# Residual rows loaded behind the last expert weights, and a new order of ScalarE's steps in the expert loop

## The chip, the cores and the metric

The kernel runs on one core of a Trainium2 chip. The metric is the device time of one execution in microseconds (us). Five engines work side by side, each with its own list of instructions: TensorE (PE in the rows; its weight loads are PEld), VectorE (DVE), ScalarE (ACT), GpSimd (POOL) and SyncE (SP, which here only issues DMAs). They are ordered by semaphores alone: an instruction adds to a semaphore when it has ended, another engine waits until the semaphore has reached a value. A wait holds up everything behind it on its own engine.

## What is computed

A small vision tower in float32: 16 images of 128x128 are cut into 64 patches each, and with one class token per image there are N = 16 x 65 = 1040 token rows of 128 numbers. Two layers follow. Only the last part of the second one matters here, a mixture of 64 experts of which each token takes two:

```
h     = _ln(x, ln1_g, ln1_b)
vals, idx = top_k(softmax(h @ Wr @ codebook.T / TEMP), 2);  w = vals / sum(vals)
eh    = silu(einsum('td,edf->tef', h, W1) + b1)        # d = 128, f = 512
eo    = einsum('tef,efd->ted', eh, W2) + b2
hmoe  = einsum('te,ted->td', combine, eo) + shared      # combine holds w
f     = silu(_ln(hmoe, ffln_g, ffln_b) @ Wf1 + bf1) @ Wf2 + bf2
return x + hmoe + f
```

The x of the last line is the residual row, the bf2 of the line before it the bias that this case is about.

## The kernel before

The tokens' rows, once per chosen expert (2080 rows), are sorted by expert into blocks of up to 128 rows (CAP). Here there are 48 blocks, in 6 trips of U = 8. Each has its own load of 512 KB of weights (W1 and W2 of its expert) into one of eight slots, ring[0] to ring[7].

Ahead of the loop GpSimd gathers the normalised rows from DRAM in 17 chunks (line 1877), TensorE transposes them (turn, line 798), and VectorE scales them into xTs (take, line 1637). One block b then goes as follows:

- TensorE, first(b), line 804: 4 groups of matmuls, W1 by the rows of the block, into PSUM bank b % 4 (RING = 4).
- VectorE, biased(b), line 1643: adds b1 and writes hpre.
- ScalarE, squash(b), line 1153: SiLU of hpre into hs. It adds one to hss.
- TensorE, second(b), line 811: 4 matmuls with W2, two blocks later: its order is first(b), second(b-2), first(b+1), second(b-1). It adds one to y_ps. In the trace each float32 matmul is two records, so that first and second have 8 records each.
- ScalarE, leave(b), line 1149: copies the output from PSUM into ysb, 8 slots deep. It adds one to ysbs. In the loop an index column is copied ahead of it (line 1172).
- GpSimd, scatter(b), line 1882: an indirect DMA that writes the 128 output rows to moe_out_rows in DRAM. It waits for ysbs and for the scatter four blocks back (semaphores yr_out0 to yr_out3).
- SP loads the weights of block b+8 (line 412) once second(b) has ended.

The first 16 blocks (PEEL x U) are written out, with other work between them; the rest runs in a hardware loop on each engine. GpSimd can't scatter before its table is decoded, around block 9, so it is behind at first and catches up. To be allowed to overwrite ysb and the index column, ScalarE waits in the loop for the scatter eight blocks back (yr_out, line 1171).

The residual rows were written to DRAM before (residual_rows) in the order of images. They are read back as resg, 8 groups of 128 rows and one of 16 (NG = 9), by two DMAs on SP's queue (lines 421 and 423, semaphore rr_in). VectorE adds bf2 to them in the function extra, three operations at blocks 12, 13 and 14 (lines 1671 to 1675, semaphore resb).

Behind the loop TensorE multiplies the combine weights by b2 (line 865), VectorE adds that to base2 (line 1704), and SP and ScalarE load the scattered rows as soon as all scatters have landed (lines 441 and 1191). The tail then runs in four parts of 1, 2, 3 and 3 groups (TAIL): combine (line 1715) and moments on VectorE, normalise on ScalarE (line 1198), transposes, Wf1 and Wf2 on TensorE (lines 883, 894 and 906). GpSimd adds base2 to resg, having waited for resb (line 1898), and VectorE's finish (line 1751) adds Wf2's product. Until the rows are there TensorE runs filler matmuls (keep_warm, line 457), whose results nobody reads.

## Time and profile before

| | us |
|---|---|
| median of 3 runs | 284.35 |
| lowest, highest | 284.28, 285.11 |
| the profiled execution | 287.19 |
| its span | 285.3 |

| engine | busy us | share of the span |
|---|---|---|
| TensorE, matmuls | 254.7 | 89% |
| TensorE, weight loads | 215.4 | 75% |
| VectorE | 169.3 | 59% |
| GpSimd | 131.7 | 46% |
| ScalarE | 130.2 | 46% |

Times in the rows count from the start of the span. The expert part takes the stretch from about 145 to 251 us, the tail the rest. The rows give the start of an instruction, how long it took, its engine, line and operation, what it wrote and read, and in brackets how long the engine had been idle ahead of it and what ended that ("<-ACT R L1149" is ScalarE's instruction of line 1149; "<-issue" is nothing that the profile shows).

### The profile page before, as it was taken

How to read it: one execution, taken by the hardware profiler on the slowest of the kernel's cores; microseconds unless marked ns; L12 is line 12 of the kernel's file. 1: busy time of each engine (PE TensorE's matmuls, PEld its weight loads, DVE VectorE, ACT ScalarE, POOL GpSimd, SP SyncE). 2: the span in 40 equal slices, each digit the busy share in tenths (PEclk: the TensorE clock that was granted, in tenths of full speed). 3: DMA queues.
4: the chain of work that ended last, by engine and by line, in shares of the span. 5: the costliest groups of instructions: out<-in, count | busy, mean ns of one | idle time of the engine just before them, and what ended most of it. 6: DMA issues, size and time to landing. Idle time of an engine off the chain costs nothing.

```text
span 285.3 us, 5531 instructions
## 1 busy us (share of the span) xinstructions
PE 254.7 (89%) x1665; PEld 215.4 (75%) x1667; DVE 169.3 (59%) x464; ACT 130.2 (46%) x330; POOL 131.7 (46%) x150
## 2 busy tenths in 40 slices
PE   8968877769899979978886999999999999996895
PEld 8946555557788854565565998999999999984774
DVE  2577798258496466897973596843333333148810
ACT  5241976853245451453311374444444444504552
POOL 0006940877997000158046662766666555511200
PEclk9997999998799999997796699999999999999799
DMA  7860000000000000011768777788989994031001
GB/s 258 294 250 1 0 1 0 0 2 1 0 0 2 0 2 1 0 34 49 233 223 284 246 230 267 240 286 295 317 299 328 311 315 158 20 112 50 9 20 47
DMA packets 17502, 36.99 MB, mean 130 GB/s; under 512 B 2879, under 2 KB 9414, under 8 KB 17226
## 3 DMA queue, kind: packets, MB, share of 16 engines
q1 hardware_dynamic: 13706, 32.99, 34.6%
q0 software_dynamic: 2080, 2.15, 2.5%
q10 hardware_dynamic: 1696, 1.61, 1.7%
q8 instruction: 10, 0.16, 0.2%
q14 instruction: 10, 0.08, 0.1%
HBM read 34.06 MB, written 4.74 MB: 136 GB/s over the span
## 4 chain that ended last, share of the span: by engine, by line
PE 67%; DVE 15%; ACT 8%; DMA 4%; issue 3%; POOL 2%; DVEq 0%; POOLq 0%; ACTq 0%
PE PS L811 15%; PE PS L804 15%; PE PS L457 5%; PE PS L906 3%; PE PS L602 3%; PE PS L614 2%; PE PS L894 2%; DMA R<-moe_rows,tabd 2%; PE PS L671 1%; PE PS L485 1%; PE PS L683 1%; PE PS L678 1%; PE PS L468 1%; PE PS L685 1%; PE PS L631 1%
## 5 line engine op out<-in xcount | busy, mean ns | idle before, releaser
L1643 DVE TENSOR_TENSOR R<-PS,b1blk 128x512 f32<-128x512 f32 x48 | 33.1, 690 | 41.7 <-PE PS L804 39.1
L804 PE MATMUL PS<-R 128*128 x384 | 54.0, 286 | 1.7 <-issue 1.7
L1153 ACT ACTIVATE R<-R 128x512 f32<-128x512 f32 x48 | 30.2, 630 | 53.0 <-DVE R L1643 53.0
L811 PE MATMUL PS<-R 128*128 128x128 f32 x384 | 51.4, 279 | 0.0
L804 PEld LDWEIGHTS PS<-R 128*128 128x128 f32 x384 | 49.3, 201 | 2.8 <-issue 2.7
L811 PEld LDWEIGHTS PS<-R 128*128 128x128 f32 x384 | 47.7, 196 | 0.0
L1882 POOL DMA_INDIRECT moe_out_rows<-R,ixs x32 | 31.4, 981 | 20.4 <-ACT R L1149 13.9
L1877 POOL DMA_INDIRECT R<-moe_rows,tabd x17 | 17.1, 1008 | 18.0 <-DVE tabd L1620 11.2
L457 PE MATMUL PS<-cst 128*128 128x256 f32 x82 | 22.9, 421 | 0.0
L1882 POOL DMA_INDIRECT moe_out_rows<-R,tabp x16 | 16.3, 1016 | 12.9 <-DVE tabp L1655 6.6
L1849 POOL TENSOR_TENSOR R<-R 128x1024 f32<-128x1024 f32 x8 | 20.5, 2604 | 0.1
L457 PEld LDWEIGHTS PS<-cst 128*128 128x128 f32 x82 | 16.9, 215 | 2.7 <-issue 0.4
L1796 POOL TENSOR_TENSOR R<-cst,R 128x1088 f32<-128x1088 f32 x2 | 4.0, 2012 | 23.1 <-DVE R L1281 23.1
L1149 ACT ACTIVATE R<-PS 128x128 f32<-128x128 f32 x48 | 12.4, 258 | 0.9 <-PE PS L811 0.9
L1326 DVE TENSOR_TENSOR RF<-PS,RF 128x260 f32<-128x260 f32 x12 | 5.1, 428 | 10.4 <-ACT RF L974 10.4
L1053 ACT ACTIVATE R<-PS,small 128x256 f32<-128x256 f32 x16 | 6.7, 470 | 9.9 <-PE PS L602 9.9
L894 PE MATMUL PS<-RF 128*128 128x128 f32 (+3 forms) x32 | 9.1, 435 | 2.0 <-ACT RF L1207 2.0
L906 PE MATMUL PS<-RF,R 128*128 128x128 f32 (+1 forms) x72 | 10.7, 295 | 0.1
L906 PEld LDWEIGHTS PS<-RF,R 128*128 128x128 f32 (+1 forms) x72 | 9.6, 193 | 1.5 <-ACT R L1213 0.6
L1902 POOL TENSOR_TENSOR R<-R 128x256 f32<-128x256 f32 (+3 forms) x5 | 3.3, 672 | 15.7 <-DVE R L1715 15.7
L1861 POOL TENSOR_SCALAR R<-R,lnv 65x128 f32<-65x128 f32 x4 | 2.9, 733 | 16.5 <-ACT R L1072 11.8
L1637 DVE TENSOR_SCALAR R<-PS,small 128x128 f32<-128x128 f32 (+1 forms) x17 | 6.7, 397 | 5.8 <-PE PS L798 5.6
(355 smaller groups left out, 511.6 us busy)
## 6 DMA issues: line engine op xcount, KB each, us to landing
R<-in_experts_w SPq DMA_DIRECT2D x48, 512.0 KB, 4.8
R<-in_L_ffn_W SPq DMA_DIRECT2D x2, 1024.0 KB, 6.1
R<-in_patches SPq DMA_DIRECT2D x2, 512.0 KB, 5.9
cst<-in_constants SPq DMA_DIRECT2D x1, 725.0 KB, 8.5
moe_rows<-R SPq DMA_DIRECT2D x1, 520.0 KB
residual_rows<-R SPq DMA_DIRECT2D x1, 520.0 KB
R<-in_tok_weights ACTq DMA_DIRECT2D x1, 512.0 KB, 4.2
RF<-in_L_ffn_Wf SPq DMA_DIRECT2D x2, 256.0 KB, 3.6
```

Source lines behind the costliest of these rows:

```text
L457: mm(PS[:, bank, at:at + width], src[:, 0:128], src[:, 0:width], start=True, stop=True)
L602: last = mm(PS[:, e % 2, c * SL:(c + 1) * SL], w1a[:, e, c * 128:(c + 1) * 128], exT[:, e].rearrange("p b k -> p (b k)"), start=True, stop ...
L804: last = mm(PS[:, j % RING, c * CAP:(c + 1) * CAP], ring[j][:, c * 128:(c + 1) * 128], xTs[:, bass.ds(begin, CAP)], start=True, stop=True)
L811: last = mm(PS[:, 4 + j % RING, 128:256], hs[:, j % RING, c * CAP:(c + 1) * CAP], ring[j][:, F1 + c * D:F1 + (c + 1) * D], start=c == 0, s ...
L894: mm(PS[:, 2 + f, 0:cols_c.stop - cols_c.start], wf1[:, f * 128:(f + 1) * 128], ff[:, cols_c], start=True, stop=True)\
L906: last = mm(PS[0:rows(g), 6 + c % 2, at], fs[:, f, gc(g)], wf2[:, f, :], start=f == 0, stop=f == 3)
L1149: nc.scalar.activation(to[:, j, :], PS[:, 4 + j % RING, 128:256], ACT.Copy).then_inc(s["ysbs"], 1)
L1153: nc.scalar.activation(hs[:, j % RING, :], hpre[:, j % RING, :], ACT.Silu).then_inc(s["hss"], 1)
L1643: v.tensor_tensor(hpre[:, j % RING, :].rearrange("p (c q) -> p c q", c=4), PS[:, j % RING, :].rearrange("p (c q) -> p c q", c=4), bias, AL ...
L1849: p.tensor_tensor(prod[:, PB * q_:PB * q_ + PB, :], spread(uf[:, q_, :], 1, PB), vf[:, 0:PB, :], ALU.mult)\
L1877: pool.indirect_dma_start(out=xg[0:n, c, :], out_offset=None, in_=xrow_dram, in_offset=bass.IndirectOffsetOnAxis(ap=tabd[0:n, c:c + 1], ax ...
L1882: pool.indirect_dma_start(out=yrow_dram, out_offset=bass.IndirectOffsetOnAxis(ap=index, axis=0), in_=rows_from[:, j, :], in_offset=None, b ...
```

## The change

Three things are done:

- SP issues the two loads of the residual rows behind the loads of all weights, and no longer between those of block 7 and block 8.
- VectorE adds the bias behind the expert loop, in two operations (8 groups at once, then the 16 rows) in place of three; the extra function loses its steps for blocks 12 to 14.
- In ScalarE's loop the wait for yr_out, the index copy, the wait for y_ps and the output copy of block b-2 come ahead of the wait for hps and the activation of block b. The 16 blocks written out ahead of the loop keep their order.

```diff
@@ SP @@
-            sp.wait_ge(s["rr_out"], 16)
-            full = NG - 1 if rows(NG - 1) < 128 else NG
-            sp.dma_start(resg[:, 0:full, :], rrow_dram[0:128 * full].rearrange("(g p) d -> p g d", p=128)).then_inc(s["rr_in"], 16)
-            if full < NG:
-                sp.dma_start(resg[0:rows(full), full, :], rrow_dram[128 * full:N]).then_inc(s["rr_in"], 16)
-
             for b in range(U, PEEL * U):
                 sp.wait_ge(s["y_ps"], b + 1)
                 load(b % U, slice(b, b + 1))
...
                     load(j, bass.ds(it * U + j, 1))
+
+            sp.wait_ge(s["rr_out"], 16)
+            full = NG - 1 if rows(NG - 1) < 128 else NG
+            sp.dma_start(resg[:, 0:full, :], rrow_dram[0:128 * full].rearrange("(g p) d -> p g d", p=128)).then_inc(s["rr_in"], 16)
+            if full < NG:
+                sp.dma_start(resg[0:rows(full), full, :], rrow_dram[128 * full:N]).then_inc(s["rr_in"], 16)
@@ ScalarE @@
             with act.Fori(PEEL, act_trips) as it:
                 for j in range(U):
+                    k = (j - 2) % U
+                    act.wait_ge(s[f"yr_out{k % RING}"], it * (16 * U // RING) + 16 * ((j - 2 - U) // RING + 1))
+                    nc.scalar.activation(ixs[:, k:k + 1], tabp[:, bass.ds(it * U + (j - 2), 1)], ACT.Copy)
+                    act.wait_ge(s["y_ps"], it * U + (j - 1 + U))
+                    leave(k, ysb)
                     act.wait_ge(s["hps"], it * U + (j + 1))
                     squash(j)
-                    k = (j - 2) % U
-                    act.wait_ge(s["y_ps"], it * U + (j - 1 + U))
-                    act.wait_ge(s[f"yr_out{k % RING}"], it * (16 * U // RING) + 16 * ((j - 2 - U) // RING + 1))
-                    nc.scalar.activation(ixs[:, k:k + 1], tabp[:, bass.ds(it * U + (j - 2), 1)], ACT.Copy)
-                    leave(k, ysb)
@@ VectorE @@
-                if b == 12:
-                    dve.wait_ge(s["rr_in"], 32)
-                    v.tensor_tensor(resg[:, 0:NG // 2, :], resg[:, 0:NG // 2, :], spread(bf2[:, :], 1, NG // 2), ALU.add)
-                if b == 13:
-                    v.tensor_tensor(resg[:, NG // 2:NG - 1, :], resg[:, NG // 2:NG - 1, :], spread(bf2[:, :], 1, NG - 1 - NG // 2), ALU.add)
-                if b == 14:
-                    v.tensor_tensor(resg[0:rows(NG - 1), NG - 1, :], resg[0:rows(NG - 1), NG - 1, :], bf2[0:rows(NG - 1), :],
-                                    ALU.add).then_inc(s["resb"], 1)
...
             v.memset(mv6[:, :, :], 1.0)
+            dve.wait_ge(s["rr_in"], 32)
+            v.tensor_tensor(resg[:, 0:NG - 1, :], resg[:, 0:NG - 1, :], spread(bf2[:, :], 1, NG - 1), ALU.add)
+            v.tensor_tensor(resg[0:rows(NG - 1), NG - 1, :], resg[0:rows(NG - 1), NG - 1, :], bf2[0:rows(NG - 1), :],
+                            ALU.add).then_inc(s["resb"], 1)
```

## Rows read from the trace of the kernel before

**Rows 1.** The page, granted TensorE clock in 40 slices of the span

```profile
PEclk9997999998799999997796699999999999999799
```

**Rows 2.** Stages: stretch, us, busy PE, PEld, DVE, ACT, POOL, clock, DMA share, GB/s

```profile
150.00:163.00 13.00, 10.69 (x52) 9.52 (x52) 5.93 (x12) 2.94 (x7) 8.62 (x9) 0.61 0.82 262
...
173.00:188.00 15.00, 14.69 (x136) 14.05 (x133) 11.55 (x26) 5.28 (x14) 9.26 (x9) 1.00 0.77 253
...
200.00:244.00 44.00, 44.00 (x397) 44.00 (x396) 17.23 (x25) 21.72 (x73) 26.18 (x28) 1.00 0.82 280
```

**Rows 3.** Chain, timeline and DMA views around the residual load and the weight loads

```profile
149.83 5.83 DMA R<-moe_rows,tabd
...
152.99 0.58 SPq L421 DMA_DIRECT2D R<-residual_rows  x1
...
156.56 2.07 PE L804 MATMUL PS<-R 128*128 x8 [0.38 <-issue]
...
R<-residual_rows SPq DMA_DIRECT2D x1, 512.0 KB, 6.9
...
L412 SPq DMA_DIRECT2D R<-in_experts_w x48: 332/333/357, 139.2 to 235.5; - x48
```

**Rows 4.** Timeline, the bias additions and what lies beside them

```profile
178.30 1.15 PE L804 MATMUL PS<-R 128*128 x8 [0.31 <-issue]
...
182.72 0.68 DVE L1671 TENSOR_TENSOR R<-R,moe 128x512 f32<-128x512 f32 x1
...
182.92 1.34 POOL L1882 DMA_INDIRECT moe_out_rows<-R,tabp  x1 [0.30 <-issue]
...
186.48 0.27 DVE L1675 TENSOR_TENSOR R<-R,moe 16x128 f32<-16x128 f32 x1
```

**Rows 5.** Timeline, the end of the expert loop

```profile
244.31 2.86 PE L811 MATMUL PS<-R 128*128 128x128 f32 x24
...
245.33 0.63 ACT L1153 ACTIVATE R<-R 128x512 f32<-128x512 f32 x1 [0.90 <-DVE R L1643]
...
245.96 0.26 ACT L1149 ACTIVATE R<-PS 128x128 f32<-128x128 f32 x1
...
246.29 0.28 ACT L1149 ACTIVATE R<-PS 128x128 f32<-128x128 f32 x1
...
247.03 0.98 POOL L1882 DMA_INDIRECT moe_out_rows<-R,ixs  x1 [0.76 <-ACT R L1149]
247.21 0.28 ACT L1149 ACTIVATE R<-PS 128x128 f32<-128x128 f32 x1 [0.55 <-PE PS L811]
...
248.32 0.98 POOL L1882 DMA_INDIRECT moe_out_rows<-R,ixs  x1 [0.30 <-issue]
```

**Rows 6.** Timeline and chain of waits, from the last scatter to the tail

```profile
249.91 0.69 DVE L1704 TENSOR_TENSOR R<-PS,R 128x512 f32<-128x512 f32 x1 [4.59 <-PE PS L865]
...
249.61 3.33 DMA moe_out_rows<-R,ixs
...
253.03 2.09 DMA R<-moe_out_rows
```

**Rows 7.** Timeline, the first block of the hardware loop

```profile
190.48 0.19 ACT L1172 ACTIVATE ixs<-tabp 128x1 uint32 x1
...
190.76 0.98 POOL L1882 DMA_INDIRECT moe_out_rows<-R,tabp  x1 [1.35 <-DMA moe_out_rows<-R,tabp]
...
192.39 0.97 PEld L811 LDWEIGHTS PS<-R 128*128 128x128 f32 x8
```

**Rows 8.** TensorE in the tail: one stretch as in rows 2, and timeline

```profile
265.00:266.00 1.00, 1.00 (x4) 0.81 (x3) 0.83 (x6) 0.75 (x2) 0.00 (x0) 0.50 0.00 0
...
262.97 0.44 PE L883 MATMUL PS<-cst,R 128*128 128x128 f32 x2 [1.06 <-ACT R L1198]
264.06 3.12 PE L894 MATMUL PS<-RF 128*128 128x256 f32 x8 [0.66 <-ACT RF L1207]
...
277.39 2.00 PE L894 MATMUL PS<-RF 128*128 128x272 f32 x8
```

## The prediction

> **What bounds the kernel now.** I began with the page. The row of granted clocks shows two places below full speed that matter here: one where the expert loop starts, one in the tail [rows 1]. The table by stage comes next. From 200 to 244 us TensorE is busy for all 44.00 of 44.00 us at the full clock, while VectorE, ScalarE and GpSimd are busy for 17 to 26 us: the steady expert loop is TensorE's. In the peeled blocks (173 to 188 us) TensorE is busy for 14.69 of 15.00 us. Only in 150 to 163 us does it idle noticeably (10.69 of 13.00), at a mean granted clock of 0.61, so mostly at the lower level of 1.2 GHz [rows 2]. Then the chain of waits and the timeline, where one stage gives way to another. At the start the chain runs through a gather of 5.83 us, which releases a transpose at 155.7; from 156.56 TensorE has no gap for a long time [rows 3]. At the end of the loop the chain leaves TensorE and goes through GpSimd's last scatters, the landing of the last one (3.33 us) and the load of the rows it wrote (2.09 us); after that the tail is a chain through VectorE, ScalarE and TensorE [rows 5, 6]. So a change can shorten the time in three ways: earlier gathers at the start, an earlier last scatter, or a better clock. Work taken off VectorE or off a queue in mid-loop buys nothing by itself.
>
> **Part 1: the residual load leaves the start of the loop.** Removed there are two DMAs of SP, 520 KB in rows of 512 bytes. They were issued at 152.99 and later on SP's queue, behind the weights of blocks 4 to 7 (four times 512 KB), and the large one landed 6.9 us after its issue, about 159.9 [rows 3]. 2 MB and 0.5 MB one after the other fit that time, so I read the queue as served in order: the residual rows moved at the end of that stretch. The gather that holds TensorE up (149.83 plus 5.83 gives 155.66) was over before. Later gathers may land sooner, but from 156.56 TensorE waits for none. Price: 0. Bounds: the residual's own share of the transfer, 520 of 2,568 KB in the 6.9 us, is 1.4 us; if it all lay ahead of that gather, removing it would gain 1.4 us. Nothing is queued behind it that could be hurt: SP's next step is a weight load that waits for TensorE, so below zero the bound is 0.
>
> **Part 2: the residual load behind the last weights.** SP issues the same two DMAs after block 47's weights, which wait only for the second matmuls of block 39, eight blocks before the end; the last of the 48 weight loads goes out at 235.5 [rows 3]. With the 6.9 us of the row they have landed by about 243, behind all weights and so in nobody's way on that queue. What stands behind them on SP are the waits for the last scatters, which end at 252.9 (249.61 plus 3.33) [rows 6], so even an issue that is blocked for some us costs nothing. They share the DMA engines with the scatters of blocks 40 to 42. A scatter is waited for only by the one four blocks later (7.1 us, at 16 matmuls or 1.8 us to a block, since 24 take 2.86 [rows 5]), so a lengthening by 1 us is covered. Price 0, bounds 0 to 0.2.
>
> **Part 3: the bias additions move from blocks 12 to 14 to behind the loop on VectorE.** Removed: two operations of 128x512 (0.68 us each, as the one at 182.72) and one of 16 rows [rows 4]. TensorE's 0.31 us of idle time in 173 to 188 lie before them, at 178.30 [rows 4], so their removal gives 0. Added: one wait, one 128x1024 operation and the one of 16 rows. Twice 0.68 less one start-up is about 1.2 us, and 0.3 for the small one: 1.5 us. They start when the last biased() has ended (it releases ScalarE at 245.33 [rows 5]), about 245.35, and end near 246.85. Behind them on VectorE are the additions of line 1704, which wait for TensorE until 249.91 [rows 6]: 3.1 us of cover. Should rr_in be late, it may be late by 3 us before the line moves, and by 6 before the combination at 255.1 (253.03 plus 2.09) does. GpSimd waits for resb only behind its last scatter. Price on VectorE: 0.
> What it may cost is on GpSimd. A scatter takes 0.98 us; the one at 182.92 took 1.34, and it started 0.20 us into the addition of line 1671 and ran beside it for 0.48 us [rows 4, 5]. So a scatter that starts inside such an operation can be up to 0.36 us longer. The new operations run from 245.35 to 246.85; the scatter of block 45 will start at about 246.49 (part 4), so it lies beside the end of the large one and the small one for some 0.3 us. In proportion (0.36 x 0.3 / 0.48) that is 0.2 us, which I take; bounds 0 and 0.36.
> The Trainium skill's page "SBUF — State Buffer", section "Who interferes with whom", says that a tensor_tensor with both inputs in SBUF takes only the read side of the port shared with GpSimd, and infers that writing descriptors isn't held up by it. By that rule the lengthening would be 0 and the sum 0.2 us better; the row of 1.34 us speaks against it, though it is one case.
>
> **Part 4: ScalarE copies the output out ahead of the activation.** Per loop block the instructions are the same five; nothing is added or removed. Before, block 45's output is ready when its second matmuls end (the 24 of three blocks run from 244.31 to 247.17, so the first 8 end two times 0.9 before that, near 245.38), but ScalarE first waits for VectorE and runs the activation of block 47 from 245.33 to 245.96, then the index copy, and the output copy runs 245.96 to 246.22. GpSimd's scatter starts 0.81 us after that, at 247.03 [rows 5]. Now the index copy lies ahead of the wait, and the copy runs at about 245.41 to 245.69: 0.53 us earlier, and its scatter at 246.50. The scatters of blocks 46 and 47 follow back to back, 1.29 us apart (247.03, 248.32, then 249.61), although their copies end at 246.57 and 247.49, so with 0.81 us they would be ready at 247.4 and 248.3. They move with the scatter of block 45: to 247.79 and 249.08.
> The price of the new order is that each activation starts about 0.3 us later. In mid-loop it has cover: block 16's ends where the index copy of 190.48 starts, and TensorE wants it at 192.39 [rows 7], so of 1.8 us 1.5 are left: 0. At the end it isn't hidden: second matmuls of 45, 46, 47 run without a pause (24 in one group [rows 5]), and those of 47 need the activation, which now ends at 246.25 to 246.4 in place of 245.96. TensorE pauses for 0.3 to 0.5 us. Its copy then ends at 247.8 to 248.0, ready for the scatter at 248.6 to 248.8, still before 249.08. The other consumers (line 1704 at 249.91, needed at 255.1) have the slack of part 3. So the pause costs nothing, and the last scatter gains 0.53 us.
> The wait for a scatter eight blocks back (yr_out) now stands ahead of the activation. In steady work such a scatter is 14 us old. At the loop's start it isn't: ScalarE's first index copy at 190.48 follows right where the scatter of block 6 has just landed, since GpSimd's own wait for the same one ended its idle time of 1.35 us at 190.76. So copy and activation of block 16 come behind it: 190.5 plus 0.19, 0.26 and 0.63 gives 191.5, some 0.9 later than now. TensorE wants that activation at 192.39 [rows 7]. 0.9 us are left; price 0, bounds 0 to 1 us should the landing come that much later.
>
> **The sum.** 0 (part 1) + 0 (part 2) - 0.20 (part 3) + 0.53 (part 4) = 0.33 us shorter. The profiled execution has a span of 285.3 us and a time of 287.19, 2.8 above the median of 284.35, so it would become 286.86, and the median 284.02. For this likeliest case alone the range is 283.5 to 284.5.
>
> **The rivals.**
> A, the clock of the tail. Between 264 and 268 the granted clock is 0.50: the 8 matmuls of 256 columns at 264.06 take 3.12 us, while 8 of 272 columns take 2.00 us at full clock, so 1.88 in proportion. Before the fall TensorE idled, for 1.06 us ahead of the transposes at 262.97 [rows 8]. The last scatter comes 0.3 to 0.5 us earlier but the filler matmuls that precede the tail end 0.3 later, so the gaps shrink by some 0.8 us. If the fall then doesn't come, 1.2 us are gained, of which ScalarE's and VectorE's chain gives about 1.0: 283.0. For: the gaps shrink; against: the longest of them, between the first and second part of the tail, is VectorE's and stays.
> B, the gather shares the engines with the residual rows. Then part 1 gives up to 1.4 us: 284.02 - 1.4 = 282.6. Against it: the order of one queue and the landing of 159.9 [rows 3]. For it: the gather's 5.83 us is long and falls just there.
> C, slower: the clock falls for longer. The shifted gaps put another stretch of the tail at the lower level, for instance the next 8 matmuls of line 894 with 384 columns, which would then cost about what A gains and more, 1.3 to 1.5 us. It decides if the fall lasts until the second and third part overlap: 284.02 + 1.4 = 285.4. The landing of scatter 6 could do the same if it came over 2 us later, which no row suggests.
> D, it doesn't do what it says: scatter 45 isn't bound by the copy but by something of GpSimd's own that also takes 0.81 us; the gain is gone and the lengthening of part 3 stays: 284.35 to 284.55. Against: the scatters of the peel follow at 1.29, so GpSimd can go faster than 1.79.
>
> **How the numbers follow.** Chances: forecast 0.54, A 0.13, B 0.10, C 0.11, D 0.12. A time 0.3% off (0.85 us, about what a measurement of this kernel can tell from no change) is below 283.5 or above 285.2. A and B lie below, and 0.04 of the forecast: faster 0.27. C lies above for most of it: 0.10. The rest is 0.63. The range of 8 in 10 takes in A and the bounds of parts 3 and 4 and reaches towards B and C, leaving out about half of each: 282.6 to 285.2.
>
> **What would show it right or wrong.** Right: scatter 45 starts about 246.5 less the shift of the loop, 0.8 us behind its copy; the three last scatters 1.29 apart; a pause of 0.3 to 0.5 us ahead of TensorE's last 8 second matmuls; line 1704 still released by TensorE. Part 1: the transpose at 155.7 doesn't move. Wrong: a gap of TensorE near 192 released by ScalarE (yr_out), a longest wait of VectorE on rr_in, a stretch of clock 0.50 that is new or gone, a scatter 45 that isn't 0.8 us behind its copy.

## The result and the profile after

| | before | after |
|---|---|---|
| median | 285.79 us (7 runs, 284.28 to 289.97) | 282.48 us (7 runs, 282.05 to 284.83) |
| profiled execution | 287.19 us | 284.01 us |
| its span | 285.3 us | 282.2 us |

The ratio is 0.9888, with a 95% interval of 0.9851 to 0.9925: the changed kernel is faster by 1.1%. Forecast were 0.33 us, measured are some 3.2. (Comparisons in this document leave disturbed executions out; medians are of all runs.) Two later comparisons of the same two kernels, on other chips, gave 0.9945 and 0.9943, or 1.6 us. So the first question is which part of the 3.2 us belongs to the change at all.

Some lines of kernel.py have other numbers in the changed kernel: the scatter stands in line 1878 (1882 before), the addition to base2 in line 1700 (1704), the first combination in 1711 (1715). Lines 1693 and 1694 are the late bias additions.

The page of the changed kernel, its span and its row of granted clock, answers to [rows 1]:

```profile
span 282.2 us, 5507 instructions
...
PEclk9997999997899999999998699999999999999999
```

The stages, with the columns of [rows 2]; the last row answers to the one of [rows 8]:

```profile
150.00:163.00 13.00, 10.51 (x60) 9.41 (x61) 6.34 (x15) 3.46 (x8) 8.80 (x9) 0.74 0.64 214
173.00:188.00 15.00, 14.68 (x128) 14.29 (x128) 10.37 (x23) 5.58 (x15) 9.88 (x10) 1.00 0.80 248
200.00:244.00 44.00, 44.00 (x397) 44.00 (x396) 16.86 (x25) 22.02 (x75) 25.35 (x27) 1.00 0.85 284
265.00:266.00 1.00, 1.00 (x10) 0.82 (x8) 0.93 (x5) 0.45 (x2) 0.00 (x0) 1.00 0.22 66
```

The steady loop is what it was: TensorE is busy for all of 200 to 244 us. The clock differs in two places: it has a mean of 0.74 in place of 0.61 where the loop starts, and 1.00 in place of 0.50 in the tail. The timeline at the end of the loop, of all engines, answers to [rows 5]:

```profile
243.44 3.10 PE L811 MATMUL PS<-R 128*128 128x128 f32 x24
...
243.89 0.98 POOL L1878 DMA_INDIRECT moe_out_rows<-R,ixs  x1 [0.86 <-ACT R L1149]
244.37 1.20 DVE L1693 TENSOR_TENSOR R<-R,moe 128x1024 f32<-128x1024 f32 x1
...
244.53 0.28 ACT L1149 ACTIVATE R<-PS 128x128 f32<-128x128 f32 x1 [0.90 <-PE PS L811]
244.70 0.62 ACT L1153 ACTIVATE R<-R 128x512 f32<-128x512 f32 x1
...
245.38 0.97 PEld L811 LDWEIGHTS PS<-R 128*128 128x128 f32 x8 [0.18 <-ACT R L1153]
...
245.62 0.99 POOL L1878 DMA_INDIRECT moe_out_rows<-R,ixs  x1 [0.76 <-ACT R L1149]
...
246.92 0.98 POOL L1878 DMA_INDIRECT moe_out_rows<-R,ixs  x1 [0.30 <-ACT R L1149]
...
248.21 0.98 POOL L1878 DMA_INDIRECT moe_out_rows<-R,ixs  x1 [0.31 <-issue]
249.28 0.69 DVE L1700 TENSOR_TENSOR R<-PS,R 128x512 f32<-128x512 f32 x1 [3.52 <-PE PS L865]
```

The output copy of block 45 (244.53, L1149) now stands ahead of the activation of block 47 (244.70, L1153). GpSimd's scatter of block 45 starts at 245.62, 0.81 us after that copy has ended. And the chain of waits from the last scatter on, which answers to [rows 6]:

```profile
248.21 2.09 DMA moe_out_rows<-R,ixs
...
250.39 2.26 DMA R<-moe_out_rows
```

The last scatter took 3.33 us to land before, now 2.09. No step and no rival of the prediction has that difference. I cut both profiled executions at the same five events:

| piece, us | before | after | difference |
|---|---|---|---|
| start of the span to the first gather | 145.65 | 146.06 | +0.41 |
| to TensorE's first() of block 5 | 19.46 | 18.15 | -1.31 |
| to the start of the last scatter | 84.50 | 84.00 | -0.50 |
| to VectorE's first combination | 5.61 | 4.55 | -1.06 |
| to the start of VectorE's last addition (the tail) | 27.15 | 26.42 | -0.73 |
| sum | 282.37 | 279.18 | -3.19 |

0.50 us is the forecast gain. To explain remain the start of the loop (1.31), the landing with the load behind it (1.06) and the tail (0.73).

### The profile page after: what moved, and what is told of

It is laid out like the page before. It is cut to its first block, busy times and chain, and to the rows that moved or that the text cites. A ratio compares the mean times of both kernels' runs of the same rounds, so it can differ in the third digit from the quotient of the medians.

```text
span 282.2 us, 5507 instructions
## 1 busy us (share of the span) xinstructions
PE 250.5 (89%) x1666; PEld 211.8 (75%) x1667; DVE 169.6 (60%) x463; ACT 130.0 (46%) x330; POOL 131.7 (47%) x150
## 4 chain that ended last, share of the span: by engine, by line
PE 62%; DVE 22%; ACT 7%; issue 4%; DMA 3%; POOL 1%; DVEq 0%; POOLq 0%; ACTq 0%
PE PS L804 16%; PE PS L811 16%; PE PS L457 5%; PE PS L602 3%; PE PS L614 2%; PE PS L906 2%; DVE R L1711 2%; PE PS L671 2%; DMA R<-moe_rows,tabd 1%; PE PS L485 1%; PE PS L683 1%; PE PS L678 1%; PE PS L468 1%; DVE R L1416 1%; PE PS L685 1%
## 5 line engine op out<-in xcount | busy, mean ns | idle before, releaser
L804 PE MATMUL PS<-R 128*128 x384 | 53.2, 283 | 1.8 <-issue 1.8
L804 PEld LDWEIGHTS PS<-R 128*128 128x128 f32 x384 | 48.4, 198 | 2.8 <-issue 2.7
L811 PEld LDWEIGHTS PS<-R 128*128 128x128 f32 x384 | 47.5, 195 | 0.2 <-ACT R L1153 0.2
L1153 ACT ACTIVATE R<-R 128x512 f32<-128x512 f32 x48 | 30.0, 624 | 22.9 <-DVE R L1643 22.8
L1149 ACT ACTIVATE R<-PS 128x128 f32<-128x128 f32 x48 | 13.1, 273 | 30.0 <-PE PS L811 30.0
L457 PEld LDWEIGHTS PS<-cst 128*128 128x128 f32 x82 | 16.3, 207 | 2.6 <-issue 0.4
L906 PEld LDWEIGHTS PS<-RF,R 128*128 128x128 f32 (+1 forms) x72 | 8.9, 180 | 2.0 <-ACT R L1213 1.2
L1431 DVE TENSOR_REDUCE kern<-R 128x8 f32<-128x1024 f32 (+1 forms) x8 | 9.8, 1226 | 0.0
```

The costliest lines, as they stand in the source:

```text
L457: mm(PS[:, bank, at:at + width], src[:, 0:128], src[:, 0:width], start=True, stop=True)
L804: last = mm(PS[:, j % RING, c * CAP:(c + 1) * CAP], ring[j][:, c * 128:(c + 1) * 128], xTs[:, bass.ds(begin, CAP)], start=True, stop=True)
L811: last = mm(PS[:, 4 + j % RING, 128:256], hs[:, j % RING, c * CAP:(c + 1) * CAP], ring[j][:, F1 + c * D:F1 + (c + 1) * D], start=c == 0, s ...
L906: last = mm(PS[0:rows(g), 6 + c % 2, at], fs[:, f, gc(g)], wf2[:, f, :], start=f == 0, stop=f == 3)
L1149: nc.scalar.activation(to[:, j, :], PS[:, 4 + j % RING, 128:256], ACT.Copy).then_inc(s["ysbs"], 1)
L1153: nc.scalar.activation(hs[:, j % RING, :], hpre[:, j % RING, :], ACT.Silu).then_inc(s["hss"], 1)
```

## The experiments

They came in four groups, each beside runs of the kernel before on the same chip. In the texts on record each theory goes by a number or a letter, with what it expects beside it.

### The three parts by themselves, and the same kernel again

First the new order of ScalarE alone (parts 1 to 3 undone):

```diff
 for j in range(U):
-    act.wait_ge(s["hps"], it * U + (j + 1))
-    squash(j)
     k = (j - 2) % U
...
     leave(k, ysb)
+    act.wait_ge(s["hps"], it * U + (j + 1))
+    squash(j)
```

> ScalarE's new order alone; residual load and bias additions as before. Theory 1 (the new order brings the last scatters forward by 0.53 us and, through the smaller gap of TensorE, spares the tail its stretch at half clock): scatter of block 45 again 0.81 us behind its copy, last three scatters 1.29 apart, a pause of 0.3 to 0.5 us ahead of the last second matmuls, tail without a stretch of clock 0.50; 1.5 to 2 us faster than before. Theory 2 (the absence of the residual load from the start of the loop brings the full clock back 2 us sooner and is the larger part): only the 0.5 us of the order here, 0.3 to 0.8 us faster, clock back near 162 us. Rival (all beyond 0.5 us was chance of single executions): 0.5 us faster and clock stretches that vary.

Then the late load with the late additions and the old order of ScalarE (part 4 undone), the late additions alone (the load stays where it was), and the changed kernel once more.

```diff
 # both: the additions go behind the loop
-                if b == 12: ...
+            dve.wait_ge(s["rr_in"], 32)
+            v.tensor_tensor(resg[:, 0:NG - 1, :], resg[:, 0:NG - 1, :], spread(bf2[:, :], 1, NG - 1), ALU.add)
 # the first of them also: SP's two loads go behind load(j, bass.ds(it * U + j, 1))
```

> Residual load behind the weights and bias in the tail; ScalarE's order as before. Theory 1: 0 to 0.3 us, the tail keeps its stretch at half clock. Theory 2: 1 to 2 us faster, TensorE's clock full again near 160 us in place of 162. Rival (chance): within 0.3 us of before. The bias addition of 1024 columns takes 1.2 us and hides in VectorE's idle time of 4.6 us in front of line 1704's addition.

> Only the bias additions move to the tail; the residual load stays between the weights of blocks 7 and 8, ScalarE's order as before. Theories 1 and 2 and the rival all say no change (within 0.2 us). A gain like that of the late residual load would say that VectorE's three operations of the peeled blocks cost time, not the DMA.

> The changed kernel once more, for a second profile beside the three parts on the same chip. Theory 1 and 2: 2.5 to 3.5 us faster than before, no half-clock stretch in the tail; theory 2 also wants the clock back near 160 us. Rival (chance): the last scatter lands after 2.1 us or after 3.3 us in either kernel, the clock comes back near 160 or 162 us in either, and the parts differ by 0.5 us or so.

| kernel | ratio to before | 95% interval | first() of block 5 | last scatter starts | landing | tail |
|---|---|---|---|---|---|---|
| changed kernel | 0.9888 | 0.9851 to 0.9925 | 18.15 | 84.00 | 2.09 | 26.42 |
| changed kernel again | 0.9945 | 0.9903 to 0.9987 | 18.08 | 84.07 | 2.09 | 26.42 |
| ScalarE's order alone | 0.9962 | 0.9929 to 0.9995 | 17.89 | 83.96 | 2.09 | 26.44 |
| late load and additions | 1.0004 | 0.9965 to 1.0044 | 17.85 | 85.06 | 2.98 | 26.43 |
| late additions alone | 1.0035 | 0.9991 to 1.0080 | 17.77 | 85.10 | 2.73 | 26.42 |

(The four columns on the right are us of one profiled execution, measured as in the table of five pieces; the kernel before has 19.46, 84.50, 3.33 and 27.15.)

Three things follow. The gain comes with ScalarE's order; the late load and additions alone bring none. The piece up to block 5 is 17.8 to 18.2 us with the load early or late and in either order, so that the 19.46 of the kernel before was one execution's clock, not a cost of the load. The tail took 26.4 us in all of these, without the half clock, although three of them keep the old order or the early load. That the profile of before was the odd one was confirmed by a single run of the kernel before in the third group:

> The kernel before once more, for a second profile. Theory F: the fetch starts 0.1 to 0.3 us ahead of line 457's fillers, before the last scatter's last packets, and the landing is 2.7 us or more. The stretches at half clock were chance in length: 13 or 16 us behind the first gather at the loop's start, and in the tail there may be none.

It had 17.59 us to block 5, 84.50 to the last scatter, a landing of 3.67 and a tail of 26.43. Its granted clock:

```profile
PEclk9997999997799999997897799999999999999999
```

The half clock near the third slice from the end in [rows 1] isn't there. So 2.0 us of the 3.2 between the two profiles (1.31 and 0.73) stand in stretches of clock that the same kernel doesn't have every time. For the tail that isn't yet the whole account (see rivals A and C below). The landing isn't of that kind: every kernel with ScalarE's new order has 2.09 so far, every one with the old 2.7 and more. ScalarE's order moves no byte of that DMA, so the cause had to be something beside it.

The late additions had a surprise as well: with the old order the last scatter starts 0.56 to 0.60 us later than in the kernel before. The timeline of the kernel with late load and additions, VectorE and GpSimd:

```profile
245.25 1.20 DVE L1693 TENSOR_TENSOR R<-R,moe 128x1024 f32<-128x1024 f32 x1
...
245.31 2.00 POOL L1878 DMA_INDIRECT moe_out_rows<-R,ixs  x1 [0.85 <-ACT R L1149]
...
247.62 0.98 POOL L1878 DMA_INDIRECT moe_out_rows<-R,ixs  x1 [0.30 <-ACT R L1149]
...
248.90 0.98 POOL L1878 DMA_INDIRECT moe_out_rows<-R,ixs  x1 [0.30 <-issue]
```

Scatter 44 started 0.06 us behind the large addition and took 2.00 us, in place of 0.98; the addition took its 1.20 all the same. In the changed kernel scatter 44 starts ahead of the addition (243.89 and 244.37), scatter 45 behind its end (245.62 and 245.57), and both take the usual 0.98 and 0.99.

### Why does the landing differ? VectorE first

What runs beside the landing in the old order and not in the new could be VectorE's additions of line 1704 (base2), which read PSUM and SBUF. Four kernels ask that, and place the late additions elsewhere. The first is the kernel before, with VectorE held back from these sums until the rows are there:

```diff
             v.memset(mv6[:, :, :], 1.0)
+            dve.wait_ge(s["yl_in0"], 32 * len(even(*TAIL[0])))
             for g in range(3):
```

> The kernel before, with VectorE's three additions of line 1704 held back until the first part of the scattered rows is loaded, so that no VectorE instruction runs beside the last scatter. Theory L (these additions, which run beside the making of the last scatter in the old order and just behind it in the new one, lengthen its landing from 2.1 to 2.7 to 3.3 us): the last scatter lands 2.1 us after its start, as under ScalarE's new order; the additions (1.8 us) then lie on the path, so the whole is 0.5 to 1 us slower. Rival (the landing depends on what ScalarE or TensorE do then, or on chance): it stays at 2.7 to 3.3 us and the whole is 1.8 us slower.

The second is the changed kernel with three more such additions of VectorE behind the last output copy; they compute nothing that is used.

```diff
+            dve.wait_ge(s["ysbs"], dve_trips * U + RING)
+            for _ in range(3):
+                link(v.tensor_tensor(sprod[:, 0, 0:512], PS[:, 6, :], sprod[:, 1, 0:512], ALU.add))
             for g in range(3):
```

> The changed kernel with three more VectorE additions of the form of line 1700 (PSUM and SBUF to SBUF, 128x512, 0.69 us each, into unused memory) behind the last output copy, beside the last two scatters. They fill VectorE's idle time and compute nothing that is used. Theory L: the last scatter lands after 2.7 to 3.3 us and the whole is 0.6 to 1.2 us slower than the changed kernel. Rival: 2.1 us and the same time.

The third is the kernel with late load and additions, the additions of the bias now behind the sums of line 1704 instead of ahead of them:

> The late residual load and ScalarE's old order, but the two bias additions behind line 1700's sums, where no scatter is being made. Theory P (a scatter that starts within the 1.2 us addition of two SBUF operands waits for its end: 2.00 us in place of 0.98 for block 44 with the late bias and the old order): all scatters 0.98 us again, the last one 0.6 us earlier than with the bias ahead of the sums; equal to the kernel before within 0.3 us. Rival (the scatter of block 44 was long for another reason): it stays at 2.0 us.

The fourth is ScalarE's order alone, and in GpSimd's loop the wait for the scatter four back ahead of the one for the output copy:

```diff
-                    pool.wait_ge(s["ysbs"], it * U + (j + 1 + RING))
                     pool.wait_ge(s[f"yr_out{j % RING}"], it * (16 * U // RING) + 16 * (j // RING))
+                    pool.wait_ge(s["ysbs"], it * U + (j + 1 + RING))
```

> ScalarE's new order with the residual load and bias as before the change, and in GpSimd's loop the wait for the scatter four blocks back ahead of the wait for the output copy. The 0.81 us from the end of the copy to the start of the scatter is partly GpSimd's work for the second wait: if so it falls to 0.3 to 0.6 us and the last scatters come 0.2 to 0.5 us earlier than with ScalarE's new order alone. If the 0.81 us is the start of the DMA instruction itself, nothing changes.

| kernel | ratio to before | 95% interval | last scatter starts | landing |
|---|---|---|---|---|
| before, sums held back | 1.0019 | 0.9978 to 1.0060 | 84.52 | 3.63 |
| changed, more additions | 0.9929 | 0.9894 to 0.9965 | 83.97 | 2.09 |
| late additions behind the sums | 0.9994 | 0.9962 to 1.0026 | 84.53 | 3.81 |
| ScalarE's order, GpSimd's waits swapped | 0.9873 | 0.9825 to 0.9921 (5 runs) | 83.94 | 2.09 |

The timeline of the first shows that the sums did move away, to 253.90, behind the rows' arrival:

```profile
253.90 1.48 DVE L1705 TENSOR_TENSOR R<-PS,R 128x512 f32<-128x512 f32 x3 [10.09 <-DMA R<-moe_out_rows]
```

Its chain of waits, and then that of the kernel with more additions:

```profile
248.10 3.63 DMA moe_out_rows<-R,ixs
```

```profile
247.32 2.09 DMA moe_out_rows<-R,ixs
```

With VectorE away the landing stays long; with more of it (the additions run at 245.99 to 248.13 and 248.46 to 250.16), it stays short. VectorE is not the cause. The text on record expected the first kernel to be 1.8 us slower in this case; the ratio says 0.5 us, with up to 1.7 inside its interval. The third kernel shows in passing what the late additions cost in the old order: away from the scatters, they cost nothing (84.53, where ahead of the sums it was 85.06). In the fourth, scatter 45 still starts 0.80 us behind its output copy, so that interval doesn't depend on the order of GpSimd's two waits. That kernel is the same as ScalarE's order alone then, and its 0.9873 beside 0.9962 tells how far two comparisons of kernels that do the same lie apart: their intervals (0.9825 to 0.9921, 0.9929 to 0.9995) don't meet, so an interval here is too narrow for a comparison across occasions, and 0.9888 beside 0.9945 needs no cause of its own.

### Why does the landing differ? The packets

So I looked at the DMA queues packet by packet around the last scatter. The view lists queue, kind, packets, MB and share of the 16 engines, in stretches of 0.2 to 0.45 us. The kernel before, in 250.80 to 251.05, 251.05 to 251.50 and 251.80 to 252.00:

```profile
q8 instruction: 1, 0.02, 24.1%
...
q0 software_dynamic: 30, 0.00, 5.0%
...
q0 software_dynamic: 2, 0.00, 0.8%
```

The changed kernel, in 249.75 to 250.05 and 250.05 to 250.30:

```profile
q0 software_dynamic: 32, 0.00, 8.0%
...
q8 instruction: 1, 0.02, 22.4%
```

The 32 small packets that a scatter ends with go out together in the changed kernel. Before, 30 of them go out by 251.36 and the last two at 251.9, half a microsecond later. A packet of 16 KB on a queue of the kind "instruction" begins at 250.91, ahead of all of them, and takes 0.96 us (24.1% of 16 engines' 0.25 us), so that it ends just as the last two begin; in all profiles such a packet takes 0.9 to 1.35 us. By the kind of its queue it is code being loaded for an engine: it comes just ahead of the scatter's packets in the kernel before, just behind them (250.16, packets by 249.96) in the changed one. In all profiles so far this was so, in us (read in stretches of 0.05 us, so that each time can be up to 0.05 us later):

| kernel | the packet of code starts | the scatter's 32 packets | landing |
|---|---|---|---|
| before | 250.91 | 251.16 to 251.36, last two 251.86 | 3.33 |
| before again | 249.60 | 249.59 to 249.76, last two 250.48 | 3.67 |
| late load and additions | 250.79 | 251.79 to 251.95, last two 252.14 | 2.98 |
| late additions alone | 249.43 | 250.29 to 250.46, last two 250.50 | 2.73 |
| before, sums held back | 249.30 | 249.70 to 249.86, last two 250.5 | 3.63 |
| late additions behind the sums | 251.38 | 251.23 to 251.38, last two 252.23 | 3.81 |
| changed | 250.16 | 249.81 to 249.96 | 2.09 |
| changed again | 251.50 | 251.00 to 251.15 | 2.09 |
| ScalarE's order alone | 250.02 | 249.52 to 249.72 | 2.09 |
| changed, more additions | 249.27 | 248.92 to 249.07 | 2.09 |
| ScalarE's order, GpSimd's waits swapped | 251.02 | 250.63 to 250.79 | 2.09 |

So the landing is long wherever the packet of code begins ahead of the scatter's last two. The held-up packets are only a part of it. In the kernel before they account for 0.5 of the 1.24 us; the rest lies behind them, since the landing comes 1.0 us after the last packet, and 0.3 us after it where the landing is short. With the late additions alone the last two packets are a mere 0.04 us behind the others, and the landing is still 0.64 us longer. How that second part comes about, no row shows.

The packet starts 0.04 to 0.24 us ahead of TensorE's filler matmuls behind the loop in most of them (0.21 and 0.34 us behind their start in two), so it seems to be TensorE's code and to move with TensorE. The traces say the same in another way. From one packet of 16 KB on this queue to the next TensorE starts 162 to 354 matmuls and weight loads outside the hardware loop (all 18 profiles), which is within a factor of about two; of the others' instructions there are 16 to 115 (VectorE), 8 to 67 (ScalarE) and 1 to 40 (GpSimd). The scatter moves with ScalarE and GpSimd. The order of the two is then a matter of some tenths, and can be turned round in both kernels.

First in the kernel before, by letting TensorE wait for the last two output copies as well, ahead of its fillers. The landing should become short with ScalarE's old order:

```diff
-            pe.wait_ge(s["ysbs"], pe_trips * U + RING - 2)
+            pe.wait_ge(s["ysbs"], pe_trips * U + RING)
             keep_warm(0, 1)
```

> The kernel before, with one number changed: TensorE waits ahead of its transposes of cmb (line 854) for the last output copy too, so that everything it does behind the loop comes 0.5 us later. Theory F (a fetch of 16 KB of instructions, one packet of the instruction queue that starts when TensorE reaches the fillers of line 457 and holds one DMA engine for about 1 us, stands ahead of the last 2 of 32 packets of the last scatter in the old order and behind them in the new one): the fetch starts about 0.5 us later, behind the packets, the last scatter lands 2.1 us after its start in place of 2.7 to 3.8, and the rows are there 0.6 to 1.2 us earlier; 0.5 to 1.2 us faster than before, though TensorE waits. Rival (ScalarE's order itself shortens the landing): 2.7 to 3.8 us, and no faster than before.

Then in the changed kernel, by two more filler matmuls long before the loop (line 793; 8 records in the trace). They are to shift what lies where in TensorE's stream of instructions, and so the point at which the next piece is loaded; the landing should become long with ScalarE's new order:

```diff
-            keep_warm(3, 2)
+            keep_warm(3, 4)
```

> The changed kernel with two more filler matmuls (4 instructions) ahead of the expert loop, in TensorE's idle time. Theory F: the boundary at which TensorE's instructions are fetched comes 4 instructions, about 0.5 us, earlier, so the fetch starts some 0.1 us ahead of the last scatter's packets, which are held up as in the old order: landing 2.7 us or more, 0.5 to 0.9 us slower than the changed kernel. Rival: landing 2.1 us, same time as the changed kernel.

And one kernel that goes after the loss at the start of the loop: the changed kernel with short fillers in TensorE's waits for the first gathers, which are to keep the granted clock up there:

```diff
             turn(1)
+            keep_warm(3, 1)
             for b in range(PEEL * U):
...
+                if b < 2:
+                    keep_warm(3, 2)
                 if b + 2 < NCH:
                     turn(b + 2)
+                if b < 2:
+                    keep_warm(3, 1)
```

> The changed kernel with seven filler matmuls (14 instructions) in TensorE's gaps around blocks 0 and 1, where the granted clock falls to 0.5. If idle time is what loses the clock, the stretch at 0.50 gets shorter or goes, and blocks 2 to 4 come up to 2 us sooner; the gathers bound that. If not, the fillers cost up to 0.5 us. Theory F: the fetch in the tail comes 14 instructions, about 1.8 us, earlier, ahead of the last scatter's packets and off them: landing 2.1 us, and the load of the rows is no longer hit by the fetch either (2.1 in place of 2.2 to 2.7 us).

The same view, of the kernel before with TensorE's later wait, in 251.10 to 251.40 and 251.40 to 251.60:

```profile
q0 software_dynamic: 32, 0.00, 8.0%
...
q8 instruction: 1, 0.02, 37.1%
```

And of the changed kernel with more fillers ahead, in 248.60 to 248.85, 248.85 to 249.10 and 249.60 to 249.80:

```profile
q8 instruction: 1, 0.02, 23.6%
...
q0 software_dynamic: 30, 0.00, 9.0%
...
q0 software_dynamic: 2, 0.00, 1.4%
```

The patterns have changed places, and the landings with them. The chains of waits, first of the kernel before with the later wait, then of the changed one with more fillers ahead:

```profile
249.60 2.09 DMA moe_out_rows<-R,ixs
...
251.79 2.53 DMA R<-moe_out_rows
```

```profile
247.26 3.54 DMA moe_out_rows<-R,ixs
...
250.90 2.10 DMA R<-moe_out_rows
```

In the first ScalarE, GpSimd and the scatter are as before (84.53 to the last scatter), the packet of code comes 0.59 us later (251.50 in place of 250.91), and the landing is 2.09. In the second all is as in the changed kernel (84.00) but the place of the fetch, and the landing is 3.54. Both rows also show that part of it comes back: the load of the rows takes 2.53 where the fetch falls beside it, 2.10 where it doesn't. From the last scatter's start to the first combination it is 4.82 against 5.84 us, so 1.0 us in all.

The times: 0.9994 (0.9963 to 1.0026) for the first and 0.9991 (0.9948 to 1.0034) for the second. The second is what the fetch should do: with it ahead of the scatter no gain of the changed kernel can be measured. The first does not show the gain that was expected (0.5 to 1.2 us): 1.0 us would be a ratio of 0.9965, just inside its interval, but so is 1.

The fillers at the loop's start: 1.0004 (0.9970 to 1.0039). The first() of block 5 comes at 16.47 us in place of 17.4 to 18.2, as wanted, but the code moved too, and with it the fetch, to just ahead of the scatter: landing 3.79. The text on record had expected the fetch 1.8 us earlier and so clear of the packets. Counted from block 5 it came 0.5 to 0.7 us earlier, which is no more than the 8 records of the kernel before this one did (0.4 to 0.8 us). Its tail has a stretch at half clock as well (27.23 us).

### The fetch moved back

If the fetch took back what the last two kernels should have shown, the later wait of TensorE must give it back to both. So the last group has both with it, beside the changed kernel and the one with more fillers ahead once more, for comparison on one chip.

```diff
 # the changed kernel with the fillers of the last kernel above, and one with keep_warm(3, 4)
-            pe.wait_ge(s["ysbs"], pe_trips * U + RING - 2)
+            pe.wait_ge(s["ysbs"], pe_trips * U + RING)
             keep_warm(0, 1)
```

> The changed kernel beside the one with two more fillers, on the same chip. Theory F: 0.5 to 1.2 us faster than that one, landing 2.1 us; 1 to 2 us faster than before (0.5 us of order, 0.6 to 1.7 us of landing, 0.1 to 0.5 us given back in the load of the rows). If the first comparison's 3.2 us is the size of the change, 3 us again.

> The changed kernel with two more fillers ahead of the expert loop, once more. Theory F: landing 3.5 us, slower than the changed kernel by 0.5 to 1.2 us. Rival (the two fillers or their place cost nothing and the earlier difference was chance): equal to the changed kernel.

> The same with TensorE's wait for the last output copy (0.3 to 0.5 us later behind the loop), so that the fetch comes behind the last scatter's packets again. Theory F: landing 2.1 us, and as fast as the changed kernel within 0.3 us. Rival: as slow as with the two fillers alone.

> The candidate for a faster version: the seven fillers around blocks 0 and 1, which keep the full clock there and bring the blocks 1.5 us forward, with TensorE's wait for the last output copy, which moves the fetch by 0.3 to 0.5 us. Theory F: landing 2.1 us in place of 3.8; 0.5 to 1.5 us faster than the changed kernel, unless the clock falls somewhere else instead.

| kernel | ratio to before | 95% interval | first() of block 5 | landing | last scatter to first combination |
|---|---|---|---|---|---|
| changed, third time | 0.9943 | 0.9906 to 0.9980 | 17.74 | 2.09 | 4.85 |
| more fillers ahead, again | 1.0040 | 0.9995 to 1.0085 | 17.66 | 3.73 | 6.03 |
| the same, TensorE waits longer | 0.9983 | 0.9939 to 1.0028 | - | - | 4.73 |
| fillers at the start, TensorE waits longer | 0.9929 | 0.9889 to 0.9970 | 16.51 | - | 4.77 |

(The one profile of the third row is of a long execution, 292.05 us; in it the scatter's packets go out at 256.60 to 256.77, the code at 257.18.) The chains of the first two, one after the other:

```profile
247.47 2.09 DMA moe_out_rows<-R,ixs
...
249.66 2.56 DMA R<-moe_out_rows
```

```profile
246.22 3.73 DMA moe_out_rows<-R,ixs
...
250.05 2.10 DMA R<-moe_out_rows
```

More fillers ahead made the landing long a second time, and the changed kernel slower by 1% (0.9943 against 1.0040, intervals that don't meet), although their own work lies before the loop and the pieces up to the last scatter are no longer (17.66 and 83.96 us, 17.44 and 84.00 the first time). The size doesn't fit so well: 1% is 2.8 us, and from the last scatter to the first combination the profiles differ by 1.2 (6.03 and 4.85). What the rest is, no run shows; both profiled executions have a span of 281.7 us. Moving the fetch back gave a part of it again (0.9983, with an interval that reaches both), where the text on record expected all of it. In the last kernel the packets of the scatter go out at 246.61 to 246.76, the code at 247.16, and the fillers at the start now keep their gain. The stages of that kernel, 151 to 158 us, and then the same stretch of the changed one (its first profile):

```profile
151.00:158.00 7.00, 6.50 (x46) 5.47 (x45) 4.12 (x9) 2.08 (x5) 4.05 (x5) 1.00 0.79 284
```

```profile
151.00:158.00 7.00, 5.18 (x23) 4.27 (x24) 2.92 (x6) 1.26 (x2) 4.22 (x5) 0.67 0.89 308
```

The granted clock there is 1.00 in place of 0.67, with TensorE busy for 6.50 of 7 us instead of 5.18. Its median is 282.96 us and its fastest run 281.03; the changed kernel beside it had 283.51 and 282.09. The intervals of the two ratios (0.9929, 0.9943) overlap, so that it is the fastest version of this study by its profile (a span of 279.2 us against 281.7) and by its median, but not beyond what the measurement can tell.

## Why the prediction was wrong

The sign was open in the forecast (0.63 for "within 0.3%"), and the size was wrong: 0.33 us forecast, 3.2 measured at first and 1.6 in the two later comparisons. All three are beyond 0.3%, and the measured median of 282.48 lies under the range.

**The step that failed** is the one from the last scatter to the tail. The sum moved the last scatter by 0.53 us and let everything behind it follow unchanged, with the landing of 3.33 us taken from [rows 6] as the price of a scatter. It wasn't: it was 2.09 us plus what a fetch of code, by all signs TensorE's, adds when it begins ahead of the scatter's last packets (0.25 us ahead of the first one here). The new order moved the scatter's packets ahead of the fetch: counted from block 5, the scatter comes 0.50 us earlier. The fetch itself hardly moved: 85.80 and 86.1 us behind block 5 in the two profiles of the kernel before, 85.95, 86.1 and 86.2 in three of the changed one. The term that is missing is 0.8 to 1.5 us, 1.2 between the means (5.61 and 5.96 us from the last scatter to the first combination before, 4.55, 4.45 and 4.85 after). With it the sum is 0.5 + 1.2 = 1.7 us or 0.6%, near what the second and third comparison gave (0.55% and 0.57%). None of the rivals had it. The landing times don't give it away: in the kernel before, the 32 scatters of the loop have a median of 4.3 us to landing, most of them while weights are loaded, and beside that 3.33 looks short. But the queues of that same profile show it, packet by packet, and I hadn't looked there because I took the row of the chain for a constant.

**The rest of the first 3.2 us** stands in the two stretches of clock (1.31 and 0.73 in the profiles). They differ between executions of one kernel: the kernel before has a tail stretch in one profile and none in the next, and 19.46 or 17.59 us to block 5. The 1.31 us are luck; the 0.73 us may be the change's in part (rival A below). The comparison of 7 runs each drew on such executions; why more of the long ones fell on one side, no run shows.

**Part 1** was right: price 0, and rival B is out. The chain names the fourth gather in some profiles and the third in others, so its rows must be compared like with like: the fourth took 5.83 us in the first profile of the kernel before, and 5.64 in the changed one's third; the third took 3.96 in the second profile of the kernel before, 4.09 in the changed one. The chains of the changed kernel's third profile and of the kernel before again:

```profile
149.85 5.64 DMA R<-moe_rows,tabd
```

```profile
148.78 3.96 DMA R<-moe_rows,tabd
```

The load makes no difference of 1.4 us there, and TensorE's block 5 comes at 17.4 to 18.2 us either way (but for the 19.46). The expected sign that the transpose at 155.7 doesn't move came true too: it starts 10.06 us behind the first gather before, 9.89 after (155.95).

**Part 2** was right: the large load was issued at 235.21, landed 5.7 us later, and VectorE didn't wait for it.

**Part 3** had 0.20 us for a scatter beside the additions, and it was 0 in the changed kernel (0.98 and 0.99), but by luck of the place: its upper bound of 0.36 was far too low. In the old order the same additions made a scatter 1.02 us longer, in both kernels that have them ahead of the sums. I had scaled the one row of 1.34 us (begun 0.20 us into an addition of 0.68) by the time of overlap. The row fits another reading better: 0.98 us of its own from when the addition ended at 183.40 gives 184.38, and it ended at 184.26; likewise 245.31 + 2.00 is 247.31, and 246.45 (the addition's end) + 0.98 is 247.43. A scatter that starts inside such an addition does little until that one is over. This also bears on the rule weighed there. The Trainium skill's page "SBUF — State Buffer", section "Who interferes with whom", infers that a tensor_tensor with both inputs in SBUF takes only the read interface, so that it contends with what GpSimd reads and not with descriptor writing. The 2.00 us in place of 0.98 say that the whole scatter is held up by this operation. Whether it is held up in writing descriptors or in reading its index column (ixs in its row), no run tells. That section's sentence on VectorE's two-port modes, that whoever issues first has the port for the whole instruction and the other blocks, fits the first of the two cases here and not the second: the scatter that began first (243.89) wasn't lengthened, but the addition that began 0.48 us into it wasn't either (1.20 us, as much as where it began first).

**Part 4** was right in mechanism, and in the size of what it gained: the copy to scatter interval of 0.81 held, the last three scatters follow 1.30 and 1.29 us apart, TensorE pauses ahead of its last 8 second matmuls (24 records take 3.10 in place of 2.86, released by ScalarE's activation), and the last scatter came 0.50 us earlier where 0.53 was forecast. The pause is 0.24 us by these rows, shorter than the 0.3 to 0.5 forecast. Rival D is out. No wait showed up at the loop's start for yr_out.

**Rivals A and C**, the clock of the tail: A seemed to have happened (1.00 in place of 0.50 in 265 to 266 us, 0.73 us less). The kernel before had the full clock there in its other profile, so the old order doesn't always bring the fall; and a kernel with the new order had it (27.23 us in the table's terms, the one with fillers at the start). But the premise of A can be looked at by itself, the idle time of TensorE ahead of the transposes of the second part. The timelines of the changed kernel, and then of the kernel before again:

```profile
260.70 0.44 PE L883 MATMUL PS<-cst,R 128*128 128x128 f32 x2 [0.27 <-ACT R L1198]
```

```profile
261.70 0.44 PE L883 MATMUL PS<-cst,R 128*128 128x128 f32 x2 [1.06 <-ACT R L1198]
262.79 1.99 PE L894 MATMUL PS<-RF 128*128 128x256 f32 x8 [0.66 <-ACT RF L1207]
```

It is 1.05 or 1.06 us [rows 8] in all nine profiles with a long landing and 0.27 to 0.49 in all nine with a short one, so it shrinks with the landing, where the argument against A had it stay. The fall came in three of the nine with the long gap (the kernel before, the same with its sums held back, and the one with fillers at the start) and in none of the nine with the short one. That isn't enough to tell A from chance: the same 1.06 us stood ahead of a fall once and not the other time in one kernel. If it is A, three of nine times 0.73 us is an estimate of its part: 0.24 us on average, which the change would gain through the landing. C had no sign in any profile of the changed kernel.

**What stays open.** The short landing was seen in every profile of the changed kernel, and taking it away took the gain (0.9991 and 1.0040), but giving it to the kernel before (0.9994) showed no gain that can be told from none. That the fetched code is TensorE's rests on three things, that it moved with TensorE's wait, that it keeps close to the fillers, and that TensorE's instructions come in the steadiest number between two such packets; no row names the engine. Of the longer landing only the part in which two packets are held up is seen (0.04 to 0.9 us of 0.6 to 1.7). And how far added instructions move the fetch I couldn't work out beforehand: 8 records moved it by 0.4 to 0.8 us counted from block 5, 28 in another place by 0.5 to 0.7.

## What to carry to other kernels

When a chain ends in a DMA's landing, look at its packets, and at every other queue in those two or three microseconds, before you take it as a price: the landing of 3.33 us was 1.2 us longer for somebody else's transfer, which a change that never touches the scatter put behind it. Where the margin between two unrelated events is a few tenths (here 0.2 to 0.4 us), any edit of code length or order can turn it round, and a wait that pins one of them can keep what other edits gain, as TensorE's later wait did for the fillers at the start (1.0004 without it, 0.9929 with it). And profile the kernel before twice: of two stretches of clock worth 2 us one was chance and the other mostly so, and both would have been taken for the effect of the change.

## What the runs showed of the hardware

- One packet of 16 KB on the queue of the kind "instruction" takes 0.9 to 1.35 us (18 profiles), and a scatter whose last packets come behind its start lands after 2.7 to 3.8 us in place of 2.09. Where it falls beside the load of the rows that follows, that takes 2.2 to 2.7 us in place of 2.1.
- An addition of VectorE with both inputs in SBUF (128x1024, 1.20 us) that starts 0.05 to 0.06 us ahead of GpSimd's scatter makes it take 2.00 us in place of 0.98. An addition that starts 0.48 us into the scatter lengthens neither.
- The same Trainium skill section says that a DMA which seems held up by VectorE is one of GpSimd's, held up in writing its descriptors. Here the landing of a GpSimd DMA was long for another reason: with VectorE idle it was 3.63 us, with three additions beside it 2.09.
- One kernel has its stretches at half clock in some executions and not in others, behind the same idle time of 1.06 us: the 8 matmuls of 256 columns in the tail took 3.12 us in one profile of the kernel before [rows 8], 1.99 in its other one.
